# First row block of the compose weights in four transfers, cast by two engines, with the first product in two pieces

## The diff under test

The first row block, which came in two loads, comes in four: the right half of `m2a` with the first group of 128 columns, the left half of `m2a`, and twice 256 columns. VectorE casts the first 128 stationary columns, and now also the next 256; ScalarE casts the halves of `m2a` one after the other, and the last 256 columns. The first high product is made in two pieces, right half and left half. The subtractions of row block 0 run over the same columns as before but for the cut at 520, and wait on both engines' casts. The loads of the row blocks 1 to 3 are the same and stand behind the four.

```diff
-S1_LOADS = [(0, 0, RA + P), (0, RA + P, RA + S1W), (1, 0, RA + 2 * P), (1, RA + 2 * P, RA + S1W)]
+RH = RA // 2
+S1_LOADS = [(0, RH, RA + P), (0, 0, RH), (0, RA + P, RA + 3 * P), (0, RA + 3 * P, RA + S1W)]
+S1_LOADS += [(1, 0, RA + 2 * P), (1, RA + 2 * P, RA + S1W)]
 S1_LOADS += [(k, 0, RA + S1W) for k in range(2, KC)]
-S1_CASTS = [(0, 0, 0, RA), (1, 0, RA + P, RA + 3 * P), (1, 0, RA + 3 * P, RA + S1W)]
+S1_CASTS_V = [(0, 0, RA, RA + P), (2, 0, RA + P, RA + 3 * P)]
+S1_CASTS = [(0, 0, RH, RA), (1, 0, 0, RH), (3, 0, RA + 3 * P, RA + S1W)]
 S1_CASTS += [(n, k, a, b) for n, (k, a, b) in enumerate(S1_LOADS) if k]
+S1_LOWS = [(0, 0, RA + P, 2, 1), (0, RA + P, RA + 3 * P, 2, 2), (0, RA + 3 * P, RA + S1W, 3, 2)]
+S1_LOWS += [(k, a, b, n + 1, 2) for n, (_, k, a, b) in enumerate(S1_CASTS) if k]
...
-            dve.wait_ge(in_s1[0], 16)
-            nc.vector.tensor_copy(s1_h[:, 0, RA:RA + P], s1[:, 0, RA:RA + P]).then_inc(s1_first, 1)
-            dve.wait_ge(s1_first, 1)
-            for m, (n, k, a, b) in enumerate(S1_CASTS):
+            for n, k, a, b in S1_CASTS_V:
                 dve.wait_ge(in_s1[n], 16)
-                dve.wait_ge(s1_hi, m + 1)
-                b = max(b, RA + P)
+                nc.vector.tensor_copy(s1_h[:, k, a:b], s1[:, k, a:b]).then_inc(s1_hi_v, 1)
+            for k, a, b, casts, casts_v in S1_LOWS:
+                dve.wait_ge(s1_hi, casts)
+                dve.wait_ge(s1_hi_v, casts_v)
                 lo(s1_l[:, k, a:b], s1[:, k, a:b], s1_h[:, k, a:b]).then_inc(s1_lo, 1)
...
-            pe.wait_ge(s1_first, 1)
+            pe.wait_ge(s1_hi_v, 1)
+            pe.wait_ge(s1_hi, 1)
+            nc.tensor.matmul(ps[:, 0, RH:RA], weight(0, 0)[0], s1_h[:, 0, RH:RA], start=True, stop=False,
+                             skip_group_check=True)
+            pe.wait_ge(s1_hi, 2)
+            nc.tensor.matmul(ps[:, 0, 0:RH], weight(0, 0)[0], s1_h[:, 0, 0:RH], start=False, stop=False,
+                             skip_group_check=True)
             for k in range(KC - 1):
                 for d in range(NS):
-                    pe.wait_ge(s1_hi, pieces_to(k, d))
-                    nc.tensor.matmul(ps[:, d, 0:RA], weight(k, d)[0], m2a(k)[0], start=k == 0, stop=False)
+                    if k == 0 and d == 0:
+                        continue
+                    if k == 0 and d < 3:
+                        pe.wait_ge(s1_hi_v, 2)
+                    else:
+                        pe.wait_ge(s1_hi, casts_to(k, d))
+                    nc.tensor.matmul(ps[:, d, 0:RA], weight(k, d)[0], m2a(k)[0], start=k == 0, stop=False,
+                                     skip_group_check=d == 0)
```

More of the change, by code:

```diff
@@ L129, in adaln_ffn @@
         in_s1 = [sem(f"in_s1_{n}") for n in range(len(S1_LOADS))]
-        s1_first = sem("s1_first")
         in_m2b, in_m1, in_b2 = sem("in_m2b"), sem("in_m1"), sem("in_b2")
@@ L135, in adaln_ffn @@
         iota_set = sem("iota_set")
-        s1_hi, s1_lo = sem("s1_hi"), sem("s1_lo")
+        s1_hi, s1_hi_v, s1_lo = sem("s1_hi"), sem("s1_hi_v"), sem("s1_lo")
         m2b_hi, m2b_lo = sem("m2b_hi"), sem("m2b_lo")
@@ L420, in _ @@
             lo(cw_l[:, 0:KC, 0:SM], m1[:], cw_h[:, 0:KC, 0:SM]).then_inc(m1_lo, 1)
-            dve.wait_ge(s1_lo, len(S1_CASTS))
+            dve.wait_ge(s1_lo, len(S1_LOWS))
             for h in range(HALVES):
@@ L583, in _, with casts_to, lows_to @@
                 nc.tensor.matmul(ps[:, BANK_B[4], :], ones[0], ones[1], start=True, stop=True)
-            def pieces_to(k, d):
+            def casts_to(k, d):
                 return 1 + max(n for n, (_, kk, a, _) in enumerate(S1_CASTS) if kk == k and a < RA + (d + 1) * P)
-            pe.wait_ge(s1_first, 1)
+            def lows_to(k, d):
+                return 1 + max(n for n, (kk, a, _, _, _) in enumerate(S1_LOWS) if kk == k and a < RA + (d + 1) * P)
+            pe.wait_ge(s1_hi_v, 1)
@@ L594, in _ @@
-                    nc.tensor.matmul(ps[:, d, 0:RA], weight(k, d)[0], m2a(k)[0], start=k == 0, stop=False)
-                for d in range(NS):
[L596 to L599, removed]
+                    if k == 0 and d == 0:
+                        continue
@@ new lines, in _ @@
+                    if k == 0 and d < 3:
[4 more added lines that the diff above has]
+                                     skip_group_check=d == 0)
+                for d in range(NS):
+                    pe.wait_ge(s1_lo, lows_to(k, d))
+                    nc.tensor.matmul(ps[:, d, 0:RA], weight(k, d)[0], m2a(k)[1], start=False, stop=False,
+                                     skip_group_check=d == 0)
+                    nc.tensor.matmul(ps[:, d, 0:RA], weight(k, d)[1], m2a(k)[0], start=False, stop=False,
+                                     skip_group_check=d == 0)
@@ L600, in _ @@
+            pe.wait_ge(s1_lo, len(S1_LOWS))
             for d in range(NS):
-                product(ps[:, d, 0:RA], weight(KC - 1, d), m2a(KC - 1), False, True).then_inc(a_done, 1)
+                product(ps[:, d, 0:RA], weight(KC - 1, d), m2a(KC - 1), False, True, d == 0).then_inc(a_done, 1)
             for d in range(NS):
```

## What the kernel has to compute

```python
def layer(x, bias_on_logits, W, Wr, A, B, b):          # both layers have this form
    base = x @ W.T + b                                 # b only in the second
    logits = x @ Wr.T + bias_on_logits                 # language bias only in the first
    w, sel = top_k(logits, 2); w = softmax(w)          # two of 8 experts
    gates = sum(one_hot(sel, 8) * w[..., None], -2)
    h = einsum('td,erd->ter', x, A)                    # rank 16
    return base + 2.0 * einsum('ter,te,eor->to', h, gates, B)

out = x + layer2(layer1(x))                            # x: 1024 tokens x 512
```

## Where the time went without the edit

| what | us |
|---|---|
| median of three runs | 75.33 (75.15 to 75.74) |
| the profiled execution's own time | 75.17 |
| its span in the profile | 73.4 |
| TensorE busy in the span | 69.1 (94%) |
| VectorE busy | 54.2 (74%) |
| ScalarE busy | 31.9 (44%) |

### Its profile

The page is one execution under the profiler, slowest core; times in us unless marked ns, Lnnn a source line. Parts: engine busy times, 40 slices in busy tenths (PEclk is TensorE's granted clock), DMA queues, the critical chain, the costliest instruction groups (busy, mean ns, idle before and its releaser), DMA issues.

```text
span 73.4 us, 1131 instructions
## 1 busy us (share of the span) xinstructions
PE 69.1 (94%) x407; PEld 60.3 (82%) x407; DVE 54.2 (74%) x124; ACT 31.9 (44%) x57; POOL 11.7 (16%) x15
## 2 busy tenths in 40 slices
PE   5979999999999999999999999998999999999950
PEld 2259999999999999999888888868988888688940
DVE  0073599179999999999999998556794963499630
ACT  6166592689989990983733030563003021300000
POOL 4000000000000000000089460686003300000000
DMA  1999999950000000000000000000000000029962
GB/s 9 304 321 386 408 435 395 414 209 9 0 0 0 4 0 0 0 0 0 0 0 0 9 0 0 0 4 0 0 9 0 0 0 0 0 92 379 381 221 72
DMA packets 3173, 7.45 MB, mean 102 GB/s; under 512 B 608, under 2 KB 992, under 8 KB 2912
## 3 DMA queue, kind: packets, MB, share of 16 engines
q1 hardware_dynamic: 3168, 7.38, 26.7%
HBM read 5.28 MB, written 2.10 MB: 101 GB/s over the span
## 4 chain that ended last, share of the span: by engine, by line
PE 85%; DMA 4%; DVE 3%; ACT 3%; issue 1%; DVEq 0%; ACTq 0%
PE ps L479 25%; PE ps L481 24%; PE ps L480 24%; PE ps L594 4%; DMA s<-in_s 4%; PE ps L598 4%; PE ps L597 4%; DVE m2b_l L316 2%; PE ps L567 1%; DVE g_l L316 1%; ACT g_h L237 1%; ACT s L243 1%; ACT s_h L247 1%; ACT m2b_h L237 1%; DVE xt L401 1%
## 5 line engine op out<-in xcount | busy, mean ns | idle before, releaser
L190 POOL TENSOR_TENSOR xt<-xt,s 128x512 f32<-128x512 f32 x8 | 10.9, 1371 | 45.3 <-ACT s L243 45.3
L316 DVE TENSOR_TENSOR s_l<-s,s_h 128x1024 fp32r<-128x1024 f32 (+5 forms) x11 | 10.0, 935 | 2.5 <-ACT s_h L247 2.5
L243 ACT COPY s<-ps 128x512 f32<-128x512 f32 x8 | 4.7, 586 | 12.2 <-PE ps L481 12.2
L479 PE MATMUL ps<-cw_h,xt_h 128*128 128x272 f32 x32 | 9.3, 289 | 0.0
L480 PE MATMUL ps<-cw_l,xt_h 128*128 128x272 f32 x32 | 9.2, 288 | 0.0
L481 PE MATMUL ps<-cw_h,xt_l 128*128 128x272 f32 x32 | 9.2, 287 | 0.0
L401 DVE SCALAR_TENSOR_TENSOR xt<-ps,bias,xt 128x512 f32<-128x512 f32 (+1 forms) x9 | 5.7, 688 | 1.6 <-PE ps L481 1.6
L247 ACT CAST s_h<-s 128x256 fp32r<-128x256 f32 (+4 forms) x7 | 4.5, 668 | 3.7 <-DMA s<-in_s 3.6
L480 PEld LDWEIGHTS ps<-cw_l,xt_h 128*128 128x128 f32 x32 | 6.0, 189 | 0.0
L481 PEld LDWEIGHTS ps<-cw_h,xt_l 128*128 128x128 f32 x32 | 6.0, 188 | 0.0
L479 PEld LDWEIGHTS ps<-cw_h,xt_h 128*128 128x128 f32 x32 | 6.0, 188 | 0.0
(11 more groups left out here) (120 smaller groups left out, 173.1 us busy)
## 6 DMA issues: line engine op xcount, KB each, us to landing
xt<-in_xt SPq DMA_DIRECT2D x2, 1024.0 KB, 9.7
out<-xt SPq DMA_DIRECT2D x7, 256.0 KB, 2.1
s<-in_s SPq DMA_DIRECT2D x2, 516.0 KB, 5.7
m2b<-in_m2b SPq DMA_DIRECT2D x1, 512.0 KB, 6.8
s<-in_s SPq DMA_DIRECT2D x1, 324.0 KB, 4.3
m<-in_m SPq DMA_DIRECT2D x1, 272.0 KB, 7.1
s<-in_s SPq DMA_DIRECT2D x1, 260.0 KB, 2.9
s<-in_s SPq DMA_DIRECT2D x1, 256.0 KB, 3.1
```

Of the source, the lines that this page charges most:

```text
L190: nc.gpsimd.tensor_tensor(result[:, h, j, :], result[:, h, j, :], terms[:, n, :], ALU.add).then_inc(x_plus, 1)
L243: nc.scalar.copy(terms[:, n, :], ps[:, bank, :]).then_inc(term_out, 1)
L316: return nc.vector.tensor_tensor(out, whole, hi.bitcast(f32), ALU.subtract)
L479: nc.tensor.matmul(out, lhs[0], rhs[0], start=start, stop=False, skip_group_check=again)
```

## Timing with the edit

Change in run time: +0.97%.

The changed kernel takes 76.28 us (median of 13 runs, 75.73 to 77.73) against 75.55 us for the kernel before (13 runs, 75.09 to 77.1): ratio 1.0097, 95% interval 1.0059 to 1.0135. It is slower by about 1%, and lies outside the forecast range. Ratios leave out runs that lie more than 1.5% above the fastest of their kernel, so they need not be the quotient of the medians; the profiled execution took 77.52 us, so the size of the loss is not read from it.

A forecast was written before the change was run, and what follows sets the result against it. The prediction took TensorE's early waits as the bound, with at most 0.38 + 0.34 = 0.72 us to win. It expected about 0.3 us of that: 75.33 - 0.3 = 75.05 us, between 74.65 and 75.6 us.

The forecast's parts named there:

- The first half product follows the warm-up at once: Kernel start: a smaller first load and halved first cast let TensorE start without its 0.38 us of idleness.
- The third load lands at 4.05 us: Row block 0: if it lands then, VectorE's first subtraction ends at about 5.15 us.
- the corrections start at about 5.2 us: Row block 0: correction products start 0.3 us earlier than before, which is the whole forecast gain.
- Later issue does no harm: Loads behind row block 0: two more issues, 0.46 us each, matter little, since transfers already in flight seem to set landing.
- its rival: Row block 1: loads pushed back 0.92 us, cast ends at 7.6 us, 0.3 us lost, 75.65 us; held unlikely.
- The chain of waits has TensorE idle no more in this stage: After the first five products: no more TensorE idleness, so later work shifts by just what is won, at most 0.72 us.
- the 0.34 us: Row block 0, first five products: 1.39 us against 1.05 us in the next block, put down to second-load and cast waits.

## Review

### Why the prediction was wrong

The forecast was 75.05 us, a gain of 0.3 us (75.33 - 0.3 is 75.03); measured were 76.28 us against 75.55 us, a loss of 1% (0.6 to 1.35%).

**The main cause: the four transfers stand in a row on one queue, and data behind the first two comes late: the third transfer, and in most traces row block 2.** With the four loads alone, on the old casts and the whole first product, the kernel took 76.73 us beside 75.26 us (four runs, of which even the lowest, 75.83 us, lies above all but one of the 13 beside them). With the new casts and the split product on the old loads it took 75.55 us, ratio 0.9993. With all of the change kept, but two of its four transfers issued from ScalarE's queue, it took 75.17 us beside 75.26 us, ratio 0.9998: the loss was undone.

The late data costs time in two ways, and the traces have each of them by itself:

- *By the third transfer.* In the three traces of the changed kernel the chain of waits runs through it. The second column group starts at 4.92 to 4.97 us (4.71 us before), and it and the three groups behind it take about 1.46 us at TensorE's half level (0.81 us before, mostly at the full level). The corrections of row block 0 so start at 6.39 to 6.44 us, for 5.52 us. From there to the first correction of row block 2 the kernel before takes 5.35 us at the full level, so that correction can't come before about 11.8 us, for 10.87 us. With nine warm-up products in place of seven in the changed kernel, in an execution of 75.99 us, the second group started at 4.96 us as well (the longer warm-up ends at about the same time), row block 2 was in time, TensorE was never idle, and the first correction of row block 2 started at 11.73 us.
- *By row block 2.* In the changed kernel's traces it was cast from 9.33 to 9.48 us on, for 7.84 us before, and its remainder was ready at 11.7 to 11.8 us, which no speed of TensorE could have made up. With the four loads alone, in an execution of 76.39 us, TensorE was at the full level from row block 0 on and waited for this remainder until 11.98 us.

Either way 0.9 to 1.1 us are lost by the first correction of row block 2, against the trace of the kernel before. That trace is of an execution of 75.17 us, 0.38 us below its median, so the measured loss is less: 0.73 us (76.28 - 75.55). Which way binds in a median run of the changed kernel is not shown: its traced executions took 76.95 to 77.52 us.

Point by point:

- *The first half product follows the warm-up at once, which wins 0.38 us.* It did start at 3.61 us in place of 4.29 us. But a product is worth only what the next one can use. The second group waited for its weights until 4.96 us, later than the 4.71 us of the kernel before, so the 0.38 us were never collected.
- *The third load lands at 4.05 us, and the corrections start at about 5.2 us, right behind the first subtraction.* This is the first step that failed, in every trace of the changed kernel: they started at 6.39 to 6.44 us. The load was cast from 4.57 to 4.62 us on, 0.5 to 0.6 us later than forecast; it stood third on the queue, issued at 1.65 us, and took 2.9 us to land, although it was a half of the earlier second load in size. And the forecast named no time for the high products of the second to fifth group, which stand between that load and the corrections: at the half level they took 1.46 us.
- *Later issue does no harm, since the transfers in flight set when the loads land.* For the first load of row block 1 this held: issued 0.92 us later, it was cast from 5.80 to 5.82 us on, for 5.95 us before. It failed for row block 2. The forecast named the later loads as its rival, but priced them at 0.3 us of loss in row block 1, held that unlikely, and looked at row block 1 alone. Row block 2 has a longer chain behind its landing, a cast of 1.05 us and a subtraction of about 1.25 us. The push was also not all: with the later loads merely issued 0.9 us later, and row block 0 in its two big loads, the kernel took 75.82 us, ratio 1.0031 (0.9996 to 1.0067).
- *The chain of waits has TensorE idle no more in this stage, so later work shifts by what is won.* True of the kernel before, but it hid that row block 2 had little slack: its subtraction ended about 0.6 us before TensorE wanted it (9.00 us plus half of 2.55 us, against 10.87 us). Nor were the 0.34 us by which the first five products took longer than the next block's all waits: the first of them was itself slow, 445 ns for a median of 344 ns.

What the half level of TensorE adds is not settled for a median run. In all three traces of the changed kernel the products of row block 0 start 0.33 us apart up to about 8.4, 9.0 and 9.6 us, and from there 0.18 us; 392 columns in 0.33 us are the 1.2 GHz level, and 0.18 us the 2.4 GHz level. The granted-clock column reads 1.00 throughout, so only the products' spacing tells. Those executions took 76.95 to 77.52 us, above the median of 76.28 us, and there the slow products, not a wait, fill the time. The loss does not need so long a stretch of it: the trace of the loads alone is at the full level from row block 0 on and loses 1.1 us by the first correction of block 2, and the one with nine warm-ups is at the full level from about 6.4 us on and loses 0.86 us. Nor is the idle time ahead of the second group enough to bring it: with 1.48 us of idle time ahead of row block 0, in another run, its five products took 1.20 us, near the full level's 1.05 us. But that idle time ahead of the second group makes long stretches of the half level more frequent is not ruled out. Executions of 76.9 us or more were 7 of 21 of the changed kernel and 5 of 12 with the second group held back on the old loads; they were 4 of 68 of the kernel before, and none of 30 in the three kernels whose traces show no idle time there (nine warm-ups, the new casts on the old loads, two queues).

The Trainium skill, in "TensorE: Matmul & The Clock Gate", section "What's actually happening", says that "the default state is throttled, and activity releases the throttle"; the traces agree in so far as the level rises only after the warm-up products, at a moment that differs from run to run (by 4.7 us in the kernel before, about 6 us with the new casts on the old loads, 8.4 us or later in the changed kernel's three).

Why row block 2 comes so late behind four smaller transfers on one queue stays open. It was cast from 9.33 to 9.53 us on in five of the six traces with them, but from 8.21 us on in that with nine warm-ups; with two transfers on one queue from 7.84 to 8.66 us on, in four traces. A lower rate of DMA is not enough to tell them apart: from 5 to 6.5 us it moved 157 to 307 GB/s with the four, 290 to 379 GB/s with the two.

### What to carry to other kernels

Splitting a first load to start sooner also moves every load behind it: follow each later piece and block from landing through cast and subtraction to the product that wants it, and take the one with the least slack, not the nearest one. Count the products that stand between a load and the next step as well, at the level at which TensorE runs there. Issuing two of the four pieces from a second queue alone took back the whole 1% here. And even so nothing was won: a first product 0.4 us earlier is worth nothing while the second one's weights land when they did before.

### What the runs showed of the hardware that was not expected

- The same bytes in the same cuts cost 1.0% when four pieces were issued from one queue and nothing when two of them were issued from another; on one queue the issues went 0.46 us apart. The Trainium skill, in "DMA: Bandwidth & Descriptors", section "Issuing engines are not separate DMA queues", says that starting transfers from several engines saves only the time it takes to initiate them, usually small beside the transfer. The second queue saved one issue of 0.46 us ahead of the third transfer and two ahead of row block 1; that is small beside the 2.9 us that the third transfer took to land, as the page has it, and yet the whole loss went with it.
- A second wait placed ahead of ScalarE's first operation moved its table load (1.28 us) from 0.73 us to 3.44 us, onto the path.
- TensorE kept or reached its full level across 1.48 us of idle time in one run, and was at its half level until 8.4 us or later after 0.6 us of idle time in three others.
